# Setup and the first two steps of a graph network anew: one queue for the fetches, W1 split ahead of the first counts, the first u in a buffer of its own, W2 split in step 1

## Chip, core and metric

One core of a Trainium2 chip runs the whole program. The metric is the device time of one execution in microseconds.

## What is computed

Sixteen graphs of 512 nodes with 256 features, and a dense 512x512 adjacency each. For each graph, two hypergraph convolutions with a ReLU and a layer norm between them, a residual sum, and then a feed-forward layer whose operands are rounded to fp8:

```python
def hypergraph_conv(x, adj, W, b):
    H = (adj != 0).astype(x.dtype)
    w = adj.reshape(N, -1)[:, :C]
    xw = jnp.einsum('ncd,hd->nch', x, W)
    Dn = jnp.einsum('nce,ne->nc', H, w)
    Dn = jnp.where(Dn > 0, 1.0 / Dn, 0.0)
    Be = H.sum(axis=1)
    Be = jnp.where(Be > 0, 1.0 / Be, 0.0)
    m = Be[:, :, None] * jnp.einsum('nce,nch->neh', H, xw)
    return Dn[:, :, None] * jnp.einsum('nce,neh->nch', H, m) + b
...
u = layernorm(x)
h = layer_norm(relu(hypergraph_conv(u, adj, W1, b1)), gamma, beta)
x = x + u + hypergraph_conv(h, adj, W2, b2)
x = x + fp8_ffn(layernorm(x), ffn_weight)   # scales from the maxima over everything
```

## The kernel before

Every engine has one instruction stream, written out by hand, and takes its instructions in that order; semaphores tie the streams together. A step n works on three batches at once: the first convolution of batch n, the second convolution of batch n - 1, and the norm of the result of batch n - 2. There are 18 such steps, and then the feed-forward layer.

Values that go into TensorE are split into a high and a low fp16 part (`_hi`, `_lo`). In step n TensorE computes the edge sums of `u` with the 0/1 mask `H` (L880; an added column of ones gives the counts), the degree sums (L919) with the transposed mask `HT`, the node sums z (L932, L933), the product with W2 of batch n - 1 (L949 to L951), the product with W1 of batch n (L957 to L959), and, for batch n - 1, the second edge sums (`edge_sums2`, L967) and `outputs` (L979).

VectorE takes the statistics of x (`x_stats`, L576, and `x_aggregate`, L582), makes `u` (L594) and the mask (L600), inverts counts (`invert_count`, L604), writes the low parts (`m_low`, `z_low` L648), the first node degrees' inverse (`degrees`, L631 is `dinv1`), `scale_xw` (L658), `make_h` (L664), `m2_low` (L669). ScalarE writes the high parts (`u_high` L421, `m_high` L425, `z_high` L434, `r_high` L453, `m2_high` L457) and does `relu` (L448) and the squares for the variance (`square`, L429). GpSimd has the powers for the inverse deviations (`x_inverse_std` L311 and L313, `row_scale` L331 to L335, `h_inverse_std` L344 and L346), `u_low` (L318), `xw_low` (L359), `r_low` (L363), and `make_base` (L323 and L325), which adds the bias and the residual in place: x1 becomes x + u + b2, through u's own buffer. So u of the next batch waits for it (`base_done`).

SP's queue fetches x and adj, and transposes the mask (L251) and the activations (L258, L264) by DMA.

The setup stands ahead of step 0 and reaches into it. The weights come in fp32. W1 is transposed on TensorE (`transpose_w1`, L889), scaled by a power of two that comes from its maximum (`row_magnitudes` L686 to L691, `first_maxima` L871, `scale_w1` L708 to L714), and split into `w1_hi` (L471, ScalarE) and `w1_lo` (`finish_w1`, L719, VectorE). GpSimd multiplies W2 by gamma and by beta (`w2g` L369, `w2b` L372); ScalarE centres it and sums the bias (L476 to L486), and at the end of step 0 the same is done for W2 as for W1 (`w2_magnitudes` L724, `prepare_w2` L990 and L998, `scale_w2` L731 to L739, `split_w2` L491 and L494, `finish_w2` L743). `edge_weights` (L696 to L704) splits the first rows of adj into three bf16 parts. In VectorE's stream the setup reads:

```python
x_statistics(0)
make_u(0)
make_mask(0)
row_magnitudes()
edge_weights()
scale_w1()
x_statistics(1)
```

## Time and profile before

| | us |
|---|---|
| median of 3 runs | 511.23 (509.72 to 511.27) |
| the profiled execution | 511.72, span 509.6 |
| TensorE busy | 450.4 (88%) |
| VectorE busy | 400.4 (79%) |
| GpSimd busy | 372.6 (73%) |
| ScalarE busy | 297.1 (58%) |
| mean granted clock of TensorE | 0.961 |

All times of events are counted from the span's start. A granted clock of 1.00 is 2.4 GHz, 0.50 is 1.2 GHz. In timelines, a bracket at the end of a row tells how long the engine was idle before it and what released it; "x3" is a count of equal instructions merged into one row. SPq and ACTq are the engines' DMA issues.

### The profile page before, as it was taken

Reading aid. Unit: us, or ns where it says so; the run is one execution under the profiler, and the core shown is the slowest. Engines: PE = TensorE matmul, PEld = TensorE weight load, DVE = VectorE, ACT = ScalarE, POOL = GpSimd, SP = SyncE. Lnnn points to the kernel's source line nnn. Section 1 sums busy time; section 2 is a strip of 40 time slices with the busy share of each in tenths; the row PEclk is TensorE's granted clock in tenths of the full one; section 3 lists DMA queues with packets and bytes.
Section 4 is the critical chain, followed back from the end, with each engine's and each line's share of the span. In section 5 each row is a group of like instructions: output and inputs, shape, how many; then the busy total and the mean of one; then the engine's idle time right before and its main releaser. Section 6 shows DMA issues by size and latency. Waiting matters only on the chain.

```text
span 509.6 us, 9901 instructions
## 1 busy us (share of the span) xinstructions
PE 450.4 (88%) x3485; PEld 328.2 (64%) x3485; DVE 400.4 (79%) x1107; ACT 297.1 (58%) x643; POOL 372.6 (73%) x381
## 2 busy tenths in 40 slices
PE   3468999999999999999999999999999997828674
PEld 2325686767676768585868686868677776617562
DVE  4787778888888888887888888888887755368996
ACT  1258475757565756575857575858575765333330
POOL 3469687878796868687878787878787763118884
PEclk9788999999999999999999999999999998878996
DMA  8728364745463737382747384648443302002545
GB/s 282 225 51 197 89 152 122 136 116 134 92 159 75 168 60 177 71 181 52 185 71 189 72 188 84 167 108 151 121 86 56 73 21 64 1 0 82 202 170 206
DMA packets 111552, 61.62 MB, mean 121 GB/s; under 512 B 103808, under 2 KB 104704, under 8 KB 109456
## 3 DMA queue, kind: packets, MB, share of 16 engines
q1 hardware_dynamic: 110624, 59.79, 47.6%
q10 hardware_dynamic: 880, 1.21, 0.9%
q8 instruction: 27, 0.44, 0.4%
q14 instruction: 21, 0.17, 0.1%
HBM read 27.43 MB, written 8.39 MB: 70 GB/s over the span
## 4 chain that ended last, share of the span: by engine, by line
PE 64%; DVE 20%; ACT 6%; issue 4%; DMA 3%; POOL 1%; ACTq 0%; SPq 0%; POOLq 0%; DVEq 0%
PE banks L880 7%; PE banks L932 6%; PE banks L949 6%; PE banks L951 6%; PE banks L950 6%; PE banks L933 5%; PE banks L957 4%; PE banks L959 4%; PE banks L958 4%; PE banks L967 4%; PE banks L968 4%; PE banks L979 3%; PE banks L980 3%; DVE x L861 3%; DVE r_parts L856 3%
## 5 line engine op out<-in xcount | busy, mean ns | idle before, releaser
L363 POOL TENSOR_TENSOR r_parts<-h,r_parts 128x512 f16<-128x512 f32 x64 | 75.7, 1184 | 26.6 <-ACT r_parts L453 24.7
L438 ACT ACTIVATE v<-x,rows 128x256 f32<-128x256 f32 x64 | 34.6, 589 | 67.9 <-POOL rows L355 67.9
L949 PE MATMUL banks<-w_hi,rT_hi 128*128 128x256 f16 x256 | 70.5, 275 | 3.2 <-DMA rT_lo<-r_parts 3.1
L951 PE MATMUL banks<-w_hi,rT_lo 128*128 128x256 f16 x256 | 70.6, 276 | 0.0
L950 PE MATMUL banks<-w_lo,rT_hi 128*128 128x256 f16 x256 | 70.6, 276 | 0.0
L359 POOL TENSOR_TENSOR rT_lo<-rT_hi,rT_lo 128x512 f16<-128x512 f32 x32 | 37.3, 1166 | 37.5 <-ACT rT_lo L443 37.5
L967 PE MATMUL banks<-rT_lo,H 128*128 128x256 f16 x256 | 58.4, 277 | 2.3 <-POOL rT_lo L359 2.3
L880 PE MATMUL banks<-u_hi,H 128*128 128x257 f16 x256 | 57.8, 283 | 2.2 <-DVE H L600 2.2
L968 PE MATMUL banks<-rT_lo,H 128*128 128x256 f16 x256 | 58.4, 277 | 0.0
L425 ACT ACTIVATE m_hi<-banks,rows 128x256 f16<-128x256 f32 x64 | 28.9, 472 | 50.0 <-DVE rows L606 50.0
L979 PE MATMUL banks<-m_hi,HT 128*128 128x256 f16 x256 | 56.8, 273 | 0.0
L980 PE MATMUL banks<-m_lo,HT 128*128 128x256 f16 x256 | 56.8, 273 | 0.0
L932 PE MATMUL banks<-HT,m_hi 128*128 128x512 f16 x128 | 49.5, 387 | 7.9 <-DVE m_lo L610 7.5
L880 PE MATMUL banks<-u_lo,H 128*128 128x256 f16 x256 | 56.4, 276 | 0.0
L664 DVE SCALAR_TENSOR_TENSOR h<-banks,rows,b_all 128x512 f32<-128x512 f32 x64 | 45.4, 741 | 11.7 <-PE banks L959 11.6
L658 DVE SCALAR_TENSOR_TENSOR rT_hi<-banks,rows,beta_w 128x256 f32<-128x256 f32 x64 | 28.0, 480 | 32.2 <-PE banks L951 30.5
L957 PE MATMUL banks<-w_hi,z_hi 128*128 128x512 f16 x128 | 49.1, 384 | 4.5 <-DVE z_lo L648 4.5
L669 DVE SCALAR_TENSOR_TENSOR m_lo<-banks,rows,m_hi 128x256 f16<-128x256 f32 x64 | 30.7, 480 | 24.7 <-ACT m_hi L457 23.8
L958 PE MATMUL banks<-w_lo,z_hi 128*128 128x512 f16 x128 | 49.3, 385 | 0.0
L933 PE MATMUL banks<-HT,m_lo 128*128 128x512 f16 x128 | 49.2, 385 | 0.0
L959 PE MATMUL banks<-w_hi,z_lo 128*128 128x512 f16 x128 | 49.2, 384 | 0.0
L405 POOL TENSOR_TENSOR HT<-r_parts,H 128x512 bf16<-128x512 f32 x32 | 39.1, 1244 | 13.0 <-DVE r_parts L856 13.0
(160 smaller groups left out, 1210.2 us busy)
## 6 DMA issues: line engine op xcount, KB each, us to landing
v<-in_adj_dram SPq DMA_DIRECT2D x16, 1024.0 KB, 5.9
x<-in_x_dram SPq DMA_DIRECT2D x16, 512.0 KB, 6.7
out_dram<-x SPq DMA_DIRECT2D x16, 512.0 KB, 2.6
v<-in_L_gnn_W_dram SPq DMA_DIRECT2D x2, 512.0 KB, 11.5
rT_hi<-r_parts SPq DMA_TRANSPOSE x64, 3.2
rT_lo<-r_parts SPq DMA_TRANSPOSE x64, 2.4
b_all<-in_L_gnn_b_dram ACTq DMA_DIRECT2D x1, 256.0 KB, 6.9
v<-in_L_gnn_gamma_dram ACTq DMA_DIRECT2D x1, 256.0 KB, 7.9
```

The lines of the kernel that those rows point to most:

```text
L363: nc.gpsimd.tensor_tensor(r_lo[:, t, :], h[:, t, :], r_hi[:, t, :], ALU.subtract).then_inc(r_lo_done, 1)
L880: ins = nc.tensor.matmul(dst[:, 0:cols], mask[:, k, PART * j:PART * (j + 1)], moving, start=(k == 0 and not low), stop=(k == TILES - 1 and ...
L932: nc.tensor.matmul(z_bank(n, d)[:, :], m_hi[:, k, PART * d:PART * (d + 1)], HT[n % SLOTS][:, :, k, :], start=(k == 0), stop=False)
L933: ins = nc.tensor.matmul(z_bank(n, d)[:, :], m_lo[:, k, PART * d:PART * (d + 1)], HT[n % SLOTS][:, :, k, :], start=False, stop=(k == TILES ...
L949: nc.tensor.matmul(dst, rT_hi[:, t, k, :], w2_hi[:, k, :], start=(k == 0), stop=False)
L950: nc.tensor.matmul(dst, rT_hi[:, t, k, :], w2_lo[:, k, :], start=False, stop=False)
L951: ins = nc.tensor.matmul(dst, rT_lo[:, t, k, :], w2_hi[:, k, :], start=False, stop=(k == FT - 1))
L958: nc.tensor.matmul(a_bank(n, t)[:, :], hi, w1_lo[:, k, :], start=False, stop=False)
L967: nc.tensor.matmul(p2_bank(n, j)[:, 0:D], mask[:, k, PART * j:PART * (j + 1)], hi, start=(k == 0), stop=False)
L968: ins = nc.tensor.matmul(p2_bank(n, j)[:, 0:D], mask[:, k, PART * j:PART * (j + 1)], lo, start=False, stop=(k == TILES - 1))
L979: nc.tensor.matmul(o_bank(n, t)[:, 0:D], stationary, m_hi[:, k, :], start=(k == 0), stop=False)
L980: ins = nc.tensor.matmul(o_bank(n, t)[:, 0:D], stationary, m_lo[:, k, :], start=False, stop=(k == TILES - 1))
```

## The change

- SP fetches in this order: x and adj of batch 0, W1, the transposition of mask 0, W2, gamma, beta, x of batch 1, b1, adj of batch 1, the FFN weight, b2, x of batch 2. ScalarE's queue keeps only the edge rows, and ScalarE does one small activation early. In step 0 SP issues the transpositions of the high and the low part tile by tile in turn, ahead of the fetches of adj 2 and x 3.
- VectorE: the setup is x_statistics(0), make_u(0), make_mask(0), edge_weights, the maximum of W1, scale_w1, finish_w1. The maximum of the FFN weight goes to `w2_magnitudes`, that of b1 behind z_low of step 0. The statistics of x of batch 1 move into step 0, those of batch 2 into step 1 behind `z_low(1,1)`. `make_u(1)` moves ahead of `make_h(0,0)`, and w2's maxima ahead of `make_h(0,3)`.
- GpSimd: `x_inverse_std(1)` goes into step 0, `make_base(0)` to the end of step 0 (through `u_first`, a buffer inside `v`), `x_inverse_std(2)` ahead of `h_inverse_std(0)` in step 1, `make_base(1)` ahead of `xw_low(0,0)` in step 1.
- ScalarE: `split_w1` ahead of step 0, the sums of W2 between and behind the two `z_high` of step 0, `bias_through_w2` behind `r_high(0,0)`. `w2_hi`, the mean and all four squares of batch 0 stand in step 1 ahead of `z_high(1,0)`.
- TensorE: W1 is transposed ahead of the first edge sums, its maxima stand inside them; `prepare_w2` has one transposition more (the FFN weight's maximum).

```diff
...
+        u_first = v[:, 0, :, :]
...
+        def u_of(g):
+            return u_first if g == 0 else u[:, :, :]
...
@@ -266,20 +273,32 @@
             fetch_x(0)
             fetch_adj(0)
             sp.dma_start(w1_raw, W1.rearrange("(k p) d -> p k d", p=PART)).then_inc(w1_in, 16)
+            transpose_mask(0)
             sp.dma_start(w2_raw, W2.rearrange("(k p) f -> p k f", p=PART)).then_inc(w2_in, 16)
+            sp.dma_start(gamma_row, gamma.partition_broadcast(PART)).then_inc(gamma_in, 16)
+            sp.dma_start(beta_row, beta.partition_broadcast(PART)).then_inc(beta_in, 16)
             fetch_x(1)
-            transpose_mask(0)
+            sp.dma_start(b1_all[:, :], b1.partition_broadcast(PART)).then_inc(b1_in, 16)
             fetch_adj(1)
+            sp.dma_start(ffn_raw.rearrange("p (k d) -> p k d", k=DT), ffn_w.rearrange("(k p) d -> p k d", p=PART)).then_inc(ffn_in, 16)
+            sp.dma_start(b2_all[:, :], b2.partition_broadcast(PART)).then_inc(b2_in, 16)
             fetch_x(2)
+
+            def transpose_r(g, t):
...
             def step(n):
                 if live(n + 1):
                     transpose_mask(n + 1)
+                if n == 0:
+                    for t in range(TILES):
+                        transpose_r(n, t)
                 if live(n + 2):
                     fetch_adj(n + 2)
                 if live(n + 3):
                     fetch_x(n + 3)
-                if live(n):
+                if 0 < n < G:
...
+                nc.gpsimd.tensor_tensor(u_of(g), u_of(g), b2_all[:, :].unsqueeze(1).to_broadcast([PART, TILES, D]), ALU.add).then_inc(base_half, 1)
                 pool.wait_ge(base_half, g + 1)
-                nc.gpsimd.tensor_tensor(x1[:, g, :, :], x1[:, g, :, :], u[:, :, :], ALU.add).then_inc(base_done, 1)
+                nc.gpsimd.tensor_tensor(x1[:, g, :, :], x1[:, g, :, :], u_of(g), ALU.add).then_inc(base_done, 1)
...
@@ -367,18 +386,24 @@
             pool.wait_ge(w2_in, 16)
             pool.wait_ge(gamma_in, 16)
             nc.gpsimd.tensor_tensor(w2g, w2_raw, gamma_row.unsqueeze(1).to_broadcast([PART, DT, F]), ALU.mult).then_inc(w2g_done, 1)
-            x_inverse_std(1)
             pool.wait_ge(beta_in, 16)
             nc.gpsimd.tensor_tensor(w2b, w2_raw, beta_row.unsqueeze(1).to_broadcast([PART, DT, F]), ALU.mult).then_inc(w2b_done, 1)
             def step(n):
-                if live(n):
+                if 1 < n < G:
                     make_base(n)
+                if n == 0:
+                    x_inverse_std(1)
+                if live(n):
                     row_scale(n)
+                if n == 1:
+                    x_inverse_std(2)
                 if live(n - 1):
                     h_inverse_std(n - 1)
                 if live(n):
                     row_eps(n)
+                if n == 1:
+                    make_base(n)
...
-                if live(n + 2):
+                if n == 0:
+                    make_base(n)
+                elif live(n + 2):
                     x_inverse_std(n + 2)
...
@@ -409,16 +436,14 @@
         def _(act):
             act.wait_ge(edge_rows_zero, 1)
             act.dma_start(edge_rows[0:G, :], edge_w_dram).then_inc(edge_in, 16)
-            act.dma_start(b1_all[:, :], b1.partition_broadcast(PART)).then_inc(b1_in, 16)
-            act.dma_start(gamma_row, gamma.partition_broadcast(PART)).then_inc(gamma_in, 16)
-            act.dma_start(beta_row, beta.partition_broadcast(PART)).then_inc(beta_in, 16)
-            act.dma_start(b2_all[:, :], b2.partition_broadcast(PART)).then_inc(b2_in, 16)
-            act.dma_start(ffn_raw.rearrange("p (k d) -> p k d", k=DT), ffn_w.rearrange("(k p) d -> p k d", p=PART)).then_inc(ffn_in, 16)
+
+            act.wait_ge(ident_done, 1)
+            nc.scalar.activation(act_gate[:, 0:1], ident[:, 0:1], ACT.Copy)
...
+                    act.wait_ge(w1T_copied, k + 1)
                     nc.scalar.activation(w1_hi[:, k, :], w1T_raw[:, k, :], ACT.Copy, scale=w_mul[:, 0:1]).then_inc(w1_hi_done, 1)
...
+            def sum_w2(o):
+                act.wait_ge(w2g_done, 1)
+                nc.scalar.activation(w2g[:, o, :], w2g[:, o, :], ACT.Copy, accum_out=w2_sum[:, o:o + 1]).then_inc(w2_sum_done, 1)
+
             def centre_w2():
-                act.wait_ge(w2g_done, 1)
-                for o in range(DT):
-                    nc.scalar.activation(w2g[:, o, :], w2g[:, o, :], ACT.Copy, accum_out=w2_sum[:, o:o + 1]).then_inc(w2_sum_done, 1)
                 act.wait_ge(w2_sum_done, DT)
                 nc.scalar.activation(w2_neg_mean[:, :], w2_sum[:, :], ACT.Copy, scale=-1.0 / F).then_inc(w2_mean_done, 1)
                 act.wait_ge(w2_mean_done, 1)
...
-            def split_w2():
+            def evict_w2():
                 for q in range(PAIRS):
                     act.wait_ge(w2_T, q + 1)
                     nc.scalar.activation(w2T_raw[:, 2 * q:2 * q + 2, :].rearrange("p k d -> p (k d)"), w2T_banks[q], ACT.Copy).then_inc(w2T_copied, 1)
...
+            split_w1()
+
             def step(n):
                 if live(n):
                     for j in range(TILES):
                         m_high(n, j)
+                if n == 1:
+                    split_w2()
+                    negative_mean(0)
+                    square(0, 0)
+                    square(0, 1)
                 if live(n - 1):
                     square(n - 1, 2)
                     square(n - 1, 3)
-                if n == 0:
-                    split_w1()
+                if n == 1:
+                    act.wait_ge(sq_done, 2)
                 if live(n):
                     z_high(n, 0)
+                    if n == 0:
+                        sum_w2(0)
...
                 if n == 0:
+                    sum_w2(1)
                     centre_w2()
-                    bias_through_w2()
...
                 if live(n):
                     relu(n, 0)
                     r_high(n, 0)
+                if n == 0:
+                    bias_through_w2()
...
                 if live(n):
                     relu(n, 3)
                     r_high(n, 3)
+                if n == 0:
+                    evict_w2()
+                elif live(n):
                     negative_mean(n)
                     square(n, 0)
                     square(n, 1)
-                if n == 0:
-                    split_w2()
...
@@ -589,9 +630,10 @@
             def make_u(g):
                 dve.wait_ge(x_rstd_done, g + 1)
-                wait(dve, base_done, g)
+                if g > 1:
+                    dve.wait_ge(base_done, g)
...
@@ -681,11 +723,11 @@
                 nc.vector.scalar_tensor_tensor(x1[:, n - 1, t, :], o_bank(n, t)[:, 0:D], dinv2[(n - 1) % 2][:, t:t + 1], x1[:, n - 1, t, :],
                                                ALU.mult, ALU.add).then_inc(x1_done, 1)
-            def row_magnitudes():
+            def w1_magnitude():
                 dve.wait_ge(w1_in, 16)
                 nc.vector.tensor_reduce(w_amax[:, 0:1], w1_raw, AX.XY, ALU.max, apply_absolute_value=True).then_inc(amax_rows, 1)
-                dve.wait_ge(ffn_in, 16)
-                nc.vector.tensor_reduce(w_amax[:, 3:4], ffn_raw, AX.X, ALU.max, apply_absolute_value=True).then_inc(amax_rows, 1)
+
+            def b1_magnitude():
                 dve.wait_ge(b1_in, 16)
...
@@ -706,7 +748,6 @@
             def scale_w1():
                 dve.wait_ge(amax_T, 1)
                 link(nc.vector.tensor_reduce(w_amax_all[:, 0:1], amax_bank[:, 0:PART], AX.X, ALU.max))
-                link(nc.vector.tensor_reduce(w_amax_all[:, 3:4], amax_bank[:, PART:2 * PART], AX.X, ALU.max))
...
             def w2_magnitudes():
                 dve.wait_ge(w2c_done, DT)
                 nc.vector.tensor_reduce(w_amax[:, 1:2], w2g, AX.XY, ALU.max, apply_absolute_value=True).then_inc(w2_amax_rows, 1)
+                dve.wait_ge(ffn_in, 16)
+                nc.vector.tensor_reduce(w_amax[:, 3:4], ffn_raw, AX.X, ALU.max, apply_absolute_value=True).then_inc(w2_amax_rows, 1)
...
             def scale_w2():
                 dve.wait_ge(w2_amax_T, 1)
                 link(nc.vector.tensor_reduce(w_amax_all[:, 1:2], w2_amax_bank[:, 0:2 * PART], AX.X, ALU.max))
+                link(nc.vector.tensor_reduce(w_amax_all[:, 3:4], ffn_amax_early_bank[:, 0:PART], AX.X, ALU.max))
...
@@ -763,10 +807,10 @@
             x_statistics(0)
             make_u(0)
             make_mask(0)
-            row_magnitudes()
             edge_weights()
+            w1_magnitude()
             scale_w1()
-            x_statistics(1)
+            finish_w1()
...
                     degrees(n)
                     keep_binv(n)
                 if n == 0:
-                    finish_w1()
+                    for t in range(TILES - 1):
+                        x_stats(1, t)
...
                 if live(n):
                     z_low(n, 0)
+                if n == 0:
+                    x_stats(1, TILES - 1)
...
                 if live(n):
                     z_low(n, 1)
+                if n == 0:
+                    x_aggregate(1)
+                    b1_magnitude()
+                if n == 1:
+                    x_statistics(2)
...
                 if live(n + 1):
                     make_mask(n + 1)
+                if n == 0:
+                    make_u(n + 1)
...
                 if live(n):
                     make_h(n, 0)
-                if live(n + 1):
+                if 0 < n < G - 1:
                     make_u(n + 1)
                 if live(n):
                     make_h(n, 1)
                     make_h(n, 2)
+                if n == 0:
+                    w2_magnitudes()
+                if live(n):
                     make_h(n, 3)
-                if n == 0:
-                    w2_magnitudes()
                 for j in range(TILES):
                     if live(n - 1):
                         m2_low(n, j)
-                    if live(n + 2):
+                    if n > 0 and live(n + 2):
                         x_stats(n + 2, j)
-                if live(n + 2):
+                if n == 0:
+                    scale_w2()
+                elif live(n + 2):
                     x_aggregate(n + 2)
-                if n == 0:
-                    scale_w2()
                 if 2 <= n < 8:
                     round_ffn_weight(n - 2)
...
             def first_maxima():
-                pe.wait_ge(amax_rows, 2)
+                pe.wait_ge(amax_rows, 1)
                 pe.wait_ge(edge_copied, 1)
-                on_all_partitions(amax_bank[:, 0:PART], w_amax[:, 0:1])
-                on_all_partitions(amax_bank[:, PART:2 * PART], w_amax[:, 3:4]).then_inc(amax_T, 1)
+                on_all_partitions(amax_bank[:, 0:PART], w_amax[:, 0:1]).then_inc(amax_T, 1)
             def first_edge_sums():
+                transpose_w1()
                 pe.wait_ge(consts_done, 5)
                 pe.wait_ge(H_done, 1)
                 pe.wait_ge(u_hi_done, 1)
                 for j in range(TILES):
                     edge_sums(0, j, ("hi",), last=False)
-                transpose_w1()
+                    if j == 2:
+                        first_maxima()
                 pe.wait_ge(u_lo_done, 1)
                 for j in range(TILES):
                     edge_sums(0, j, ("lo",))
-                first_maxima()
...
             def prepare_w2():
-                pe.wait_ge(w2_amax_rows, 2)
-                pe.wait_ge(a_done, 1)
+                pe.wait_ge(w2_amax_rows, 3)
+                pe.wait_ge(a_done, 2)
+                on_all_partitions(ffn_amax_early_bank[:, 0:PART], w_amax[:, 3:4])
                 on_all_partitions(w2_amax_bank[:, 0:PART], w_amax[:, 1:2])
                 on_all_partitions(w2_amax_bank[:, PART:2 * PART], w_amax[:, 2:3])
```

## Rows read from the trace of the kernel before

**Rows 1.** Windows: start:end and length, busy us (instructions) per engine, clock, DMA, GB/s.
```profile
46.60:70.50 23.90, 23.88 (x192) 17.37 (x191) 17.64 (x49) 15.15 (x35) 17.21 (x17) 1.00 0.51 125
...
70.50:95.30 24.80, 24.80 (x203) 18.40 (x201) 20.18 (x66) 16.59 (x38) 20.25 (x21) 1.00 0.62 126
...
0.00:19.60 19.60, 7.84 (x62) 5.97 (x62) 9.53 (x31) 3.42 (x4) 6.50 (x15) 0.99 0.95 288
```

**Rows 2.** Chain that ended last: start us, us, what; from the span's start to 75.
```profile
4.05 11.83 DMA v<-in_L_ffn_weight_dram
...
32.85 0.45 PE banks L957
...
44.43 4.67 PE banks L880 x32
...
70.53 3.51 PE banks L880 x32
```

**Rows 3.** Timeline, setup and step 0: start us, us, engine, line, operation, count, idle before.
```profile
9.85 2.05 POOL L318 TENSOR_TENSOR u_lo<-u,u_hi 128x1024 f16<-128x1024 f32 x1 [2.59 <-ACT u_hi L421]
...
12.29 1.22 DVE L686 TENSOR_REDUCE rows<-v 128x1 f32<-128x1024 f32 x1 [2.47 <-DMA v<-in_L_gnn_W_dram]
...
17.54 0.24 DVE L698 CAST edge_w<-v 128x64 bf16<-128x64 f32 x1
...
18.71 0.28 DVE L708 TENSOR_REDUCE rows<-banks 128x1 f32<-128x128 f32 x1
...
19.93 0.15 DVE L713 TENSOR_SCALAR rows<-rows 128x1 f32<-128x1 f32 x1
...
20.53 1.06 DVE L576 BATCH_NORM_STATS2 rows<-x 128x6 f32<-128x256 f32 x3
...
21.93 0.13 DVE L604 TENSOR_SCALAR rows<-banks 128x1 f32<-128x1 f32 x1
...
24.59 1.32 ACT L471 ACTIVATE w_hi<-x,rows 128x512 f16<-128x512 f32 x2
...
28.43 0.60 ACT L434 ACTIVATE z_hi<-banks 128x512 f16<-128x512 f32 x1 [1.13 <-PE banks L933]
```

**Rows 4.** Line L251, first two mask transpositions: SP's ns min/median/max, then issue to landing.
```profile
L251 SPq DMA_TRANSPOSE HT<-H x2: 1979/3906/5832, 9.8 to 33.9; - x2
...
DMA to landing us min/median/max: 4.3/6.1/7.9
```

**Rows 5.** Timeline of VectorE and GpSimd around the first degrees and W1's low part.
```profile
25.65 2.35 POOL L323 TENSOR_TENSOR u<-u,b_all 128x1024 f32<-128x1024 f32 x1
...
25.94 2.08 DVE L631 TENSOR_SCALAR rows<-rows 128x4 f32<-128x4 f32 x1
...
28.01 3.49 DVE L719 SCALAR_TENSOR_TENSOR w_lo<-x,rows,w_hi 128x512 f16<-128x512 f32 x2
...
28.08 2.88 POOL L325 TENSOR_TENSOR x<-x,u 128x1024 f32<-128x1024 f32 x1
```

**Rows 6.** Timelines of step 0's z and of step 1, ScalarE, GpSimd and VectorE.
```profile
31.43 1.27 DVE L648 SCALAR_TENSOR_TENSOR z_lo<-banks,z_hi 128x512 f16<-128x512 f32 x2
...
50.60 0.71 ACT L429 ACTIVATE z_lo<-h,rows 128x512 bf16<-128x512 f32 x1
...
51.30 0.58 ACT L434 ACTIVATE z_hi<-banks 128x512 f16<-128x512 f32 x1
...
54.79 1.01 POOL L346 TENSOR_TENSOR rows<-rows 128x4 f32<-128x4 f32 x1
...
55.94 0.88 DVE L658 SCALAR_TENSOR_TENSOR rT_hi<-banks,rows,beta_w 128x256 f32<-128x256 f32 x2 [1.63 <-POOL rows L346]
...
56.73 1.22 DVE L600 TENSOR_SCALAR H<-v 128x2048 f16<-128x2048 f32 x1
...
60.44 1.86 DVE L594 TENSOR_SCALAR u<-x,rows 128x256 f32<-128x256 f32 x4
...
65.16 0.48 DVE L669 SCALAR_TENSOR_TENSOR m_lo<-banks,rows,m_hi 128x256 f16<-128x256 f32 x1 [0.75 <-ACT m_hi L457]
```

More of the change, by code:

```diff
@@ L393, in step @@
                         r_low(n, t)
-                if live(n + 2):
+                if n == 0:
+                    make_base(n)
+                elif live(n + 2):
                     x_inverse_std(n + 2)
@@ L491, in split_w2 @@
                     nc.scalar.activation(w2T_raw[:, 2 * q:2 * q + 2, :].rearrange("p k d -> p (k d)"), w2T_banks[q], ACT.Copy).then_inc(w2T_copied, 1)
+            def split_w2():
                 act.wait_ge(w2T_copied, PAIRS)
```

17 lines of the change are left out of this document (9 added, 8 removed).

## The prediction, made before the changed kernel was run

> **What bounds the kernel now.** I read the windows first. From 46.6 us on TensorE is busy in all of a stretch (23.88 of 23.90 us, then 24.80 of 24.80) at the full granted clock, and one batch takes 24.8 us [rows 1]. The code of steps 2 to 17 is not edited, so what the change is worth is settled ahead of the point where the edge sums of batch 2 begin: 70.53 us [rows 2]. I then read the chain of waits up to that point. It enters by the FFN weight's transfer (4.05 to 15.88), passes through VectorE's setup, reaches the first product with W1 at 32.85, the edge sums of batch 1 at 44.43 (they end at 49.10, called E below) and those of batch 2 at 70.53 [rows 2]. Last I read the timelines of the engines around these points. So the time after is 70.53 plus or minus what two stretches gain or lose: up to the first product with W1 (32.85, called P), and from P to the edge sums of batch 2, now 16.25 + 21.43 = 37.7 us.
>
> **Why P is late now.** VectorE takes W1's maximum at 12.29, then stands until 15.88 for the FFN weight, and comes to the first count only at 21.93 [rows 3]. From there it takes 10.9 us to P, and two collisions with GpSimd are in it. The first `dinv1`, four elements per partition, starts at 25.94 while GpSimd's `make_base(0)` runs (25.65 to 28.00), and takes 2.08 us. Of the pair of `w1_lo` (3.49 us together) the second waits until the other half of `make_base(0)` is over, and that half itself took 2.88 instead of 2.35 us because the first `w1_lo` was ahead of it [rows 5]. The rows show an exclusive turn: a VectorE tensor_scalar from SBUF to SBUF, or one with two SBUF inputs, and a GpSimd tensor operation wait for each other, and whoever waits gets in at the next boundary. Here it costs 1.9 + 2.1 us.
>
> **Setup, step by step.** Edits with one answer: the gate activation moves ScalarE's table load into idle time; `u_first` takes away a wait of `make_u(1)` that is long over; ScalarE's five small DMAs go to SP's queue. All 0.
> The first u and the first mask (done at 9.8) depend on x and adj of batch 0, which are still fetched first: 0. The transposition of the first mask is issued at 9.85 as before. It held SP for 5.83 us behind a full queue; the second one, behind an empty queue, took 1.98 and landed 4.3 us after its issue [rows 4], so here at 14.15. W2, gamma, beta, x1, b1, adj1, ffn, b2 and x2 are now queued behind it. At the 288 GB/s of the first 19.6 us [rows 1], W2 (0.52 MB) lands at 16.0, gamma (0.26) at 16.9, beta 17.8, x1 19.6, b1 20.5, adj1 (1.05) 24.1, all but gamma well ahead of their readers. Gamma's bounds are 15.9 and 17.9, one us either side.
> VectorE after the mask: the edge weights. The first copy comes from PSUM (0.2). The casts and subtractions behind it take from 17.54 to a little past the next operation's start at 18.71, 1.3 us [rows 3]. They would now start at 10.1, under GpSimd's `u_low(0)`, 9.85 to 11.90 [rows 3]. No row shows a cast against GpSimd; the cost lies between 0 and 1.8, and I take 1.8, since `dinv1` and `w1_lo` are the nearest rows [rows 5]. They end at 13.2. W1's maximum is 1.22, to 14.4; TensorE's transposition with both hand-overs 0.5; the scale chain runs from 18.71 to 20.08 now [rows 3], less 0.33 for the maximum that left it, so 1.04: 16.0. ScalarE's first `w1_hi` is 0.66 [rows 3]: 16.7. There `finish_w1` now stands ahead of the counts, so VectorE waits in it and every count behind it waits too.
> GpSimd's `w2g` (a 128x1024 operation, 2.35 us like the halves of `make_base` [rows 5]) starts when gamma lands, 16.9. It and `w1_lo` are ready within half a us of each other, and either order collides. VectorE first: `w1_lo` 0 to 17.4, `w2g` to 19.8, `w1_lo` 1 to 20.5. GpSimd first (16.4): `w2g` to 18.7, `w1_lo` 0 to 19.4, `w2b` to 21.7, `w1_lo` 1 to 22.4. The first count is then at 20.5 or 22.4 instead of 21.93.
> From the count to P: 10.9 now. Without the 1.9 of `dinv1` and without `w1_lo` on this path it is no longer VectorE that is late, though it has the x_stats of batch 1 there (the last three took 1.06 [rows 3]), but TensorE's node sums: the second `z_high` starts at 28.43, 6.5 after the first count [rows 3]. With it (0.6), the second `z_low` (0.64 [rows 6]) and the hand-overs that makes 7.9. P is 28.4 or 30.3; middle 29.3, a gain of 3.5 us (2.6 to 4.5). W1 landing early does not shorten this chain: its maximum is queued behind the edge weights. If W1 landed at 12.2 as now, the hi sums would be pushed back and TensorE's maxima by some 0.2.
>
> **From P to E.** Before `make_h(0,0)` VectorE now has x_aggregate, b1's maximum, the mask and u of batch 1 (0.4 + 0.9 + 1.2 + 1.9), so h starts at P + 4.4 instead of P + 2.7. The W2 maximum and FFN maximum go before the fourth h, which no longer holds them up. TensorE gets the maxima at P + 8.9 instead of P + 9.3, has one transposition more, and must wait for `u_low(1)`, now behind `bias_through_w2` on ScalarE, until P + 10.9. E comes out at P + 16.3 against 16.25: no gain, bounds 0.7 either way.
>
> **From E to batch 2: here it is given back.** ScalarE now has `split_w2` (1.15), the mean (0.2) and two squares more (0.71 each [rows 6]) between m_hi of batch 1 and `z_high(1,0)`, which moves from E + 2.2 (51.30 [rows 6]) to E + 4.95. Two z_high of 0.58, overlapped a little, and then the rest of two z_low (1.27 for a pair [rows 6]) bring it to E + 7.0, where VectorE runs `x_statistics(2)`, 1.85 us (1.4 of bn_stats by [rows 3], 0.45 of aggregation): E + 8.85. GpSimd has `x_inverse_std(2)` ahead of `h_inverse_std(0)`, each a sum of 0.2 and a power of 1.01 [rows 6] with hand-overs, 1.35 and 1.3: the first scaled xw can start at E + 11.6. Now it starts at 55.94, E + 6.84 [rows 6]. Behind it GpSimd has `row_eps`, then all of `make_base(1)`, 4.7 us, and only then `xw_low`. So xw_lo 0 (1.16) is there at E + 17.7 at the earliest and xw_lo 1 at E + 18.9. TensorE wants them at 63.5 (70.53 less two groups of 3.51 [rows 2]), E + 14.4. Without any collision edge_sums2 ends at 18.9 + 3.1 = E + 22.0 instead of E + 17.9, a loss of at least 4.0.
> Collisions: `make_mask(2)` (1.22 [rows 6]) is issued at E + 12.4, inside the first half of `make_base(1)` (11.9 to 14.2), runs to 15.4, and the second half is over at 17.75. `make_u(2)` needs that end, and its four parts (0.4 each) take turns with `xw_low`. It ends between 19.2 and 22.8, where now it ends at 62.30, E + 13.2. From the end of u to the first m2_lo it is 65.64 - 62.30 = 3.3 us now [rows 6], 3.6 with a `relu` that waits for its h; then the outputs (3.5) with m_hi pacing them, 4.1. That gives batch 2 at E + 26.9 to E + 30.5, against 21.43: a loss of 5.5 to 9.1. I take 7.3. The wait of TensorE for w2_lo (`make_base(0)` now ends at P + 19.3, and w2_lo slides from P + 20.0 to 20.7 or 21.0) lies under this loss.
>
> **Sum.** 511.72 (the profiled execution, span 509.6) - 3.5 + 0 + 7.3 = 515.5. The runs' median is 0.5 below the profiled execution, so 515.0.
>
> **What the skill adds.** `dinv1` took 2.08 us under GpSimd's operation [rows 5]. The Trainium skill ("SBUF — State Buffer", its section on the shared port pair) says that the pair is an exclusive lock held for a whole instruction, and lists casts, and two-input operations against a GpSimd operation that reads SBUF, among those that take it. By that rule the edge weights do lose their 1.8 us and the sum stays at 515.0; were it wrong for them, rival 1 below would gain.
>
> **The rivals.**
> 1 (faster, 507.3). The edge casts don't wait for `u_low(0)`. `w1_hi` is then ready at 14.85, both `w1_lo` are over at 16.2, before gamma can have landed, and the counts start there. `dinv1` waits for `w2b` until 21.5, P is 24.8, a gain of 8.0. If the mask of batch 2 also passes beside `make_base(1)`, step 1 loses 4.0 to 4.3: -3.9. It decides from `w1_hi` at 15.5. For it: no row shows a cast blocked. Against it: four-element operations were. 0.24.
> 2 (no change, 511.9). Gamma lands after 17.4, so both `w1_lo` pass ahead of `w2g`; counts at 18.1, `dinv1` behind `w2b` until 22.8, P at 26.2: -6.6 + 7.3 = +0.7. It needs a DMA rate 20% below the 288 GB/s. 0.18.
> 3 (the new order of fetches does nothing). W1's early landing gives 0, as worked out above; what moves P is the order on VectorE. That is inside the forecast.
>
> **How the numbers follow.** The forecast (515.0) has 0.58; its own range is 512.2 (4.5 gained, 5.5 lost) to 517.7 (2.6 and 9.1). With the 0.7 of P to E on top and rivals 1 (0.24) and 2 (0.18) inside down to their centres, the range is 507.0 to 518.5. 0.3% (1.5 us) is about what a measurement of this kernel can tell from no change. Faster: rival 1 and the low edge of rival 2, 0.25. Same: the rest of rival 2 and the low edge of the forecast, 0.18. Slower: 0.57.
>
> **What would show it.** In the trace after: the edge casts start at 10.1 but the first ends near 12.1; `w1_lo` takes over 2 us once or twice; the first count at 20 to 22.5; P at 28 to 30.5; E 16.3 later; x_stats of batch 2 just ahead of the first scaled xw at E + 11.6; the longest pause of TensorE in step 1 ends with `xw_low`; batch 2 some 29 us after E, at about 74. The prediction is wrong if the counts start before 18 (setup misjudged) or if batch 2 begins less than 25 us after E (`make_base(1)` not in the way).

## The result and the profile after

The changed kernel takes 509.24 us (median of 15 runs, 507.22 to 510.02), the kernel before 511.18 (15 runs): ratio 0.9947, interval 0.9924 to 0.9970. It is 0.5% faster, where 0.7% slower was forecast. The profiled execution took 510.02 us, the longest of the 15 (before 511.72), its span is 507.8 us (before 509.6), the mean granted clock 0.964 (0.961).

Windows of the kernel after (start:end and length, busy us and count of PE, PEld, DVE, ACT, POOL, clock, DMA share, GB/s). They answer to [rows 1]; the second is P to E, the third the last 12.9 us ahead of batch 2:

```profile
0.00:19.60 19.60, 8.86 (x62) 6.94 (x63) 12.56 (x40) 5.80 (x9) 5.48 (x15) 0.91 0.74 223
25.69:40.45 14.76, 12.35 (x78) 8.04 (x79) 12.61 (x36) 10.79 (x24) 11.49 (x12) 0.88 0.41 81
55.70:68.60 12.90, 9.03 (x67) 6.66 (x67) 10.80 (x25) 9.20 (x21) 10.20 (x8) 0.87 0.71 193
68.60:93.40 24.80, 24.80 (x203) 18.39 (x201) 20.60 (x66) 17.18 (x41) 20.51 (x22) 1.00 0.62 129
```

The chain that ended last, after (start us, us, what), answers to [rows 2]:

```profile
35.89 4.56 PE banks L935 x32
68.61 3.51 PE banks L935 x32
```

From 68.61 us on a batch takes 24.8 us with TensorE never idle, as before. The median, 509.24 us, lies inside the range of the prediction (507.0 to 518.5), which was drawn down that far for its two rivals; its own forecast ended at 512.2, and the direction that it held likeliest, slower, is not what came. The edge sums of batch 2 begin 1.9 us earlier (68.61 against 70.53 in [rows 2]), and the span is 1.8 us shorter. So the measuring point was well chosen. What stands ahead of it, from the rows:

| | before | after | forecast |
|---|---|---|---|
| P, first product with W1 | 32.85 | 25.69 | 28.4 or 30.3 |
| P to E | 16.25 | 14.76 | 16.3 |
| E to batch 2 | 21.43 | 28.16 | 26.9 to 30.5 |
| sum of the differences | | -7.16 - 1.49 + 6.73 = -1.92 | -3.5 + 0 + 7.3 = +3.8 |

The loss in step 1 is there as forecast. The gains ahead of it are 5.2 us larger. The timelines of the kernel after in the setup (start us, us, engine, line, operation, count, idle before), for [rows 3] and [rows 5]:

```profile
9.92 2.05 POOL L337 TENSOR_TENSOR u_lo<-v,u_hi 128x1024 f16<-128x1024 f32 x1 [2.59 <-ACT u_hi L446]
...
10.06 2.01 DVE L740 CAST edge_w<-v 128x64 bf16<-128x64 f32 x1
...
15.88 1.33 ACT L497 ACTIVATE w_hi<-x,rows 128x512 f16<-128x512 f32 x2 [4.90 <-DVE rows L754]
...
16.70 1.42 DVE L760 SCALAR_TENSOR_TENSOR w_lo<-x,rows,w_hi 128x512 f16<-128x512 f32 x2 [0.80 <-ACT w_hi L497]
18.04 0.15 DVE L646 TENSOR_SCALAR rows<-banks 128x1 f32<-128x1 f32 x1
...
18.29 2.35 POOL L388 TENSOR_TENSOR x<-v 128x1024 f32<-128x1024 f32 x1 [6.32 <-DMA v<-in_L_gnn_gamma_dram]
...
22.07 0.90 DVE L673 TENSOR_SCALAR rows<-rows 128x4 f32<-128x4 f32 x1
...
27.81 1.38 DVE L636 TENSOR_SCALAR u<-x,rows 128x256 f32<-128x256 f32 x4
```

The first edge cast is held until `u_low(0)` is over (2.01 us; without a neighbour it is 0.24, in cast_last below), `w1_hi` starts at 15.88: both as forecast. But GpSimd stands idle until 18.29 for gamma, and by then both `w1_lo` are over, 1.42 us for the two. The first count is at 18.04 (21.93 in [rows 3]). SP's issues, and then the landing of gamma by the source view of L278, say why:

```profile
12.01 0.97 SPq L277 DMA_DIRECT2D v<-in_L_gnn_W_dram  x1
13.02 0.48 SPq L278 DMA_DIRECT2D v<-in_L_gnn_gamma_dram  x1
```

```profile
DMA to landing us min/median/max: 5.1/5.1/5.1
```

Gamma lands at 13.02 + 5.1 = 18.1, W2 (4.2 us after its issue) at 16.2. The forecast was 16.9 and 16.0.

Step 1, timelines of VectorE, ScalarE and GpSimd after, for [rows 6]:

```profile
50.66 1.01 POOL L365 TENSOR_TENSOR rows<-rows 128x4 f32<-128x4 f32 x1
...
51.79 2.36 POOL L342 TENSOR_TENSOR u<-u,b_all 128x1024 f32<-128x1024 f32 x1
51.82 0.87 DVE L700 SCALAR_TENSOR_TENSOR rT_hi<-banks,rows,beta_w 128x256 f32<-128x256 f32 x2 [2.83 <-POOL rows L365]
52.61 2.62 DVE L642 TENSOR_SCALAR H<-v 128x2048 f16<-128x2048 f32 x1
54.23 3.21 POOL L344 TENSOR_TENSOR x<-x,u 128x1024 f32<-128x1024 f32 x1
57.40 2.32 POOL L378 TENSOR_TENSOR rT_lo<-rT_hi,rT_lo 128x512 f16<-128x512 f32 x2
57.55 3.80 DVE L636 TENSOR_SCALAR u<-x,rows 128x256 f32<-128x256 f32 x4 [0.88 <-POOL x L344]
```

The longest of TensorE's waits, 25 to 70 us, after (us in total, times, longest), and a piece of the chain that ended last:

```profile
PE banks L1022 <- POOL rT_lo L378: 2.9, 1, 2.9
```

```profile
58.62 2.73 DVE u L636 x3
```

The first scaled xw starts at 51.82, E + 11.4 (forecast 11.6, before 6.84). The mask of batch 2 collides with both halves of `make_base(1)` (2.62 instead of 1.22 us; the second half 3.21 instead of 2.35). `xw_low` starts only at 57.40. The longest pause of TensorE ends with it, and the four parts of `make_u(2)` take 3.80 us instead of 1.86. The chain itself does not pass through that pause. It goes through `make_base(1)` (to 57.45), `make_u(2)`, ScalarE and the first m2_lo to the outputs, which start at 64.74; TensorE has by then waited another 0.9 us for that m2_lo. So to take the pause away is not yet to gain it (base1_behind below).

### The profile page after: what moved, and what is told of

Its sections match the earlier page's. It is cut to its first block, busy times and chain, and to the rows that moved or that the text cites. A ratio compares the mean times of both kernels' runs of the same rounds, so it can differ in the third digit from the quotient of the medians.

```text
span 507.8 us, 9904 instructions
## 1 busy us (share of the span) xinstructions
PE 450.9 (89%) x3485; PEld 328.1 (65%) x3485; DVE 404.0 (80%) x1107; ACT 297.1 (59%) x644; POOL 371.8 (73%) x381
## 4 chain that ended last, share of the span: by engine, by line
PE 59%; DVE 22%; ACT 8%; issue 6%; POOL 4%; DMA 1%; POOLq 0%; SPq 0%; DVEq 0%; ACTq 0%
PE banks L935 6%; PE banks L987 6%; PE banks L1004 5%; PE banks L1006 5%; PE banks L1005 5%; PE banks L988 5%; PE banks L1022 4%; PE banks L1023 4%; PE banks L1014 3%; PE banks L1034 3%; PE banks L1013 3%; PE banks L1012 3%; PE banks L1035 3%; DVE x L916 3%; DVE r_parts L911 3%
## 5 line engine op out<-in xcount | busy, mean ns | idle before, releaser
L1022 PE MATMUL banks<-rT_lo,H 128*128 128x256 f16 x256 | 59.7, 281 | 5.2 <-POOL rT_lo L378 5.2
L1023 PE MATMUL banks<-rT_lo,H 128*128 128x256 f16 x256 | 59.6, 281 | 0.0
L711 DVE SCALAR_TENSOR_TENSOR m_lo<-banks,rows,m_hi 128x256 f16<-128x256 f32 x64 | 30.6, 480 | 24.8 <-ACT m_hi L482 24.0
L432 POOL TENSOR_TENSOR HT<-r_parts,H 128x512 bf16<-128x512 f32 x32 | 39.1, 1245 | 12.9 <-DVE r_parts L911 12.9
```

The costliest lines, as they stand in the source:

```text
L1022: nc.tensor.matmul(p2_bank(n, j)[:, 0:D], mask[:, k, PART * j:PART * (j + 1)], hi, start=(k == 0), stop=False)
L1023: ins = nc.tensor.matmul(p2_bank(n, j)[:, 0:D], mask[:, k, PART * j:PART * (j + 1)], lo, start=False, stop=(k == TILES - 1))
```

## The experiments

Two questions are open after the two traces. For the setup: did the gain come because gamma landed late, so that both `w1_lo` got through (this is what the expectation of w2_first calls C), or through the new order of work whatever gamma does? For step 1: do the 6.7 us come from the places of `x_statistics(2)`, the powers and `make_base(1)`, or from something else that the change moves there, such as ScalarE's `split_w2`, so that moving those items changes nothing? All numbers at a glance; the times and ratios are against runs of the kernel before on the same chip (511.18 us for after; 513.29 us, 23 runs, for w2_first, x2_step0, hstd_first and base1_behind; 512.65, 17 runs, for the others), E and batch 2 are of the profiled executions:

| run | median us (runs) | ratio | span | E | E to batch 2 | batch 2 |
|---|---|---|---|---|---|---|
| before | 511.18 (15) | 1 | 509.6 | 49.10 | 21.43 | 70.53 |
| after | 509.24 (15) | 0.9947 [0.9924, 0.9970] | 507.8 | 40.45 | 28.16 | 68.61 |
| w2_first | 513.48 (12) | 1.0006 [0.9981, 1.0031] | 513.0 | 45.41 | 28.16 | 73.57 |
| old_new1 | 515.94 (12) | 1.0049 [1.0028, 1.0070] | 513.9 | 50.00 | 26.58 | 76.58 |
| x2_step0 | 508.42 (6) | 0.9902 [0.9871, 0.9932] | 505.8 | 39.97 | 26.62 | 66.59 |
| hstd_first | 507.80 (6) | 0.9888 [0.9860, 0.9916] | 506.2 | 40.11 | 26.92 | 67.03 |
| base1_behind | 511.50 (12) | 0.9959 [0.9940, 0.9979] | 509.9 | 39.69 | 31.19 | 70.88 |
| cast_last | 508.74 (6) | 0.9905 [0.9876, 0.9933] | 506.3 | 39.18 | 28.17 | 67.35 |
| best2 | 504.38 (6) | 0.9828 [0.9799, 0.9856] | 502.5 | 39.23 | 24.28 | 63.51 |

The ratios of the different groups and the traces agree only to some 1.5 us: hstd_first is 3.0 us below after by the ratios, and 1.6 by its trace.

**w2_first: gamma lands earlier, everything else as after.**

```diff
-            transpose_mask(0)
             sp.dma_start(w2_raw, W2.rearrange("(k p) f -> p k f", p=PART)).then_inc(w2_in, 16)
+            transpose_mask(0)
```

> The changed kernel with W2 fetched ahead of the transposition of mask 0, so that gamma is the first transfer behind it and lands near 16.3 instead of 18.1. Theory C (the setup gained more than forecast only since gamma landed after both low parts of W1): GpSimd's product with gamma starts at about 16.3, ahead of the first low part of W1 (ready at 16.7), which then ends near 19.4, the second near 22.4; the first count at 22.4 instead of 18.0, the first product with W1 at 28 to 30.5 instead of 25.7, total 3 to 4.6 us longer. Rival D (early W1 and a warm TensorE made the gain): under 0.7 us.

Timelines of w2_first, GpSimd and VectorE:

```profile
16.17 2.34 POOL L388 TENSOR_TENSOR x<-v 128x1024 f32<-128x1024 f32 x1 [4.17 <-DMA v<-in_L_gnn_gamma_dram]
16.57 5.23 DVE L760 SCALAR_TENSOR_TENSOR w_lo<-x,rows,w_hi 128x512 f16<-128x512 f32 x2 [0.81 <-ACT w_hi L497]
...
21.73 0.14 DVE L646 TENSOR_SCALAR rows<-banks 128x1 f32<-128x1 f32 x1
```

Gamma lands two us earlier (4.17 us of waiting instead of 6.32), GpSimd is 0.4 us ahead of the first `w1_lo`, and the pair takes 5.23 instead of 1.42 us. P moves from 25.69 to 30.88, batch 2 by 5.0 us, the span by 5.2, and the ratio from 0.995 to 1.001. So the gain hung on gamma's landing: an operand that arrives two us earlier takes all of it away. Not all of the 5.2 us at P is the collision: the first count comes 3.7 us later (21.73 against 18.04), and the other 1.5 are node sums. TensorE stood idle for 4.4 us ahead of them and ran the first twelve of the sixteen at the 1.2 GHz level (0.59 to 0.63 us each); after, idle for 1.0 us, it ran all of them at the full clock (0.38). By the ratios, 1.0006 against 0.9947, the cost is 3.0 us; the two traces show more, and only 0.6 of that is their place among the runs (w2_first's is 1.35 us above its median, after's 0.8 above its own). It is also the case that the prediction described (P 30.3, batch 2 "at about 74"), though at P two misses cancel: the count is 0.7 us earlier than its 22.4, the way from there to P 9.15 us where it had 7.9.

**old_new1: the kernel before with step 1's new order alone.** The setup, the place of W2's split and `make_base(0)` are as before; `x_statistics(2)`, `x_inverse_std(2)` and `make_base(1)` go where the change puts them.

```diff
-                if live(n):
+                if n != 1 and live(n):
                     make_base(n)
+                if live(n):
                     row_scale(n)
+                if n == 1:
+                    x_inverse_std(2)
...
                 if live(n):
                     row_eps(n)
+                if n == 1:
+                    make_base(n)
...
                     z_low(n, 1)
+                if n == 1:
+                    x_statistics(2)
```

> The kernel before, with only the order of step 1 changed as in the changed kernel: statistics and power of x of batch 2 in step 1, make_base(1) ahead of xw_low. Theory A (that order costs 6 to 7 us in the changed kernel): here z_low is 1.8 us earlier, since W2's split and the first two squares stay in step 0, so the cost is a bit smaller, 4.5 to 6 us: batch 2 begins at 75 to 76.5 instead of 70.5, ratio to before about 1.010. Rival B (the cost is ScalarE's): under 1 us, ratio 1.000 to 1.002.

Waits of TensorE up to 75 us and timeline of VectorE in old_new1:

```profile
PE banks L974 <- POOL rT_lo L359: 2.7, 2, 2.2
```

```profile
60.58 2.62 DVE L605 TENSOR_SCALAR H<-v 128x2048 f16<-128x2048 f32 x1
...
65.52 3.80 DVE L599 TENSOR_SCALAR u<-x,rows 128x256 f32<-128x256 f32 x4 [0.88 <-POOL x L325]
```

The mask's 2.62 us, `make_u`'s 3.80 us and the pause ending with `xw_low` come back in the old kernel. E to batch 2 grows by 26.58 - 21.43 = 5.2 us of the 6.7 that the change loses. The remaining 1.6 are not in these moves; `split_w2` and the squares on ScalarE and `make_base(0)`, which this run leaves at their old places, are what is left to cause them; no run tells these apart. The median rose by only 3.3 us, a ratio of 1.005 where about 1.010 was expected. In the profiled execution E is 0.9 later as well (the FFN weight landed at 17.12 instead of 15.88), which makes 6.05 at batch 2, but the span grew by 4.3. The part that comes back is in the tail of the last step; windows of 25 us at the same distance from batch 15's edge sums, old_new1 and then before:

```profile
431.32:456.32 25.00, 16.37 (x128) 13.24 (x128) 11.12 (x36) 7.21 (x16) 6.63 (x12) 0.93 0.10 23
```

```profile
425.02:450.02 25.00, 18.03 (x128) 14.12 (x128) 11.12 (x36) 6.63 (x14) 5.48 (x11) 0.86 0.10 23
```

The same 128 matmuls take 1.7 us less at a granted clock of 0.93 than at 0.86. So this stretch can give or take 1.7 us by its clock, and no edit near it explains that.

**x2_step0: statistics and deviation of batch 2 in step 0.**

```diff
-                if n == 1:
-                    x_statistics(2)
...
                 if n == 0:
+                    x_statistics(2)
                     scale_w2()
...
-                if n == 1:
-                    x_inverse_std(2)
...
                 if n == 0:
+                    x_inverse_std(2)
                     make_base(n)
```

> The changed kernel with the statistics of x of batch 2 back at the end of step 0 (VectorE ahead of scale_w2, x_inverse_std(2) ahead of make_base(0) on GpSimd). Theory A (step 1 loses time by a chain: statistics of x 2, its power, the power for h, make_base(1), xw_low): the first scaled xw starts at 48.6 instead of 51.8, make_base(1) runs 48.7 to about 54.7 and still stands ahead of xw_low; batch 2 begins some 2.8 us earlier (2 to 4), at about 65.8. Rival B (the loss is ScalarE's: W2's split and four squares ahead of z_high): batch 2 at 68.6 as now, at most 0.5 us earlier.

Timeline of GpSimd in x2_step0:

```profile
43.16 3.44 POOL L344 TENSOR_TENSOR x<-x,v 128x1024 f32<-128x1024 f32 x1
46.58 0.30 POOL L350 TENSOR_SCALAR rows<-rows 128x4 f32<-128x4 f32 x1
```

h's power starts at E + 8.7 instead of E + 10.2, and batch 2 comes 2.0 us earlier: the low end of what was expected. (E itself is 0.5 earlier by the clock of TensorE, as shown below, and that is not passed on: `z_low` of step 1 starts at 46.12, after at 45.95. So for this run and the next two batch 2 is the column to read, and not E to batch 2.) The rest went into a new collision. `x_inverse_std(2)` pushes `make_base(0)` back by 1.7 us, its second half then comes behind a w2_lo of 1.28 us that got its turn first (3.44 instead of 2.36 us), and `row_scale` is the one that h waits for (46.58 against 43.82).

**hstd_first: h's deviation ahead of that of x2.**

```diff
-                if n == 1:
-                    x_inverse_std(2)
                 if live(n - 1):
                     h_inverse_std(n - 1)
+                if n == 1:
+                    x_inverse_std(2)
```

> The changed kernel with h_inverse_std(0) ahead of x_inverse_std(2) on GpSimd in step 1. Theory A: h's power at 47.8, scaled xw right behind the statistics at 49.0 instead of 51.8, but make_base(1) still has to wait for the power of x 2 and starts only some 0.6 earlier: batch 2 about 1.7 us earlier (1 to 2). If the late h alone were the cause and make_base(1) were not: 2.8 us. Rival B: 0.

Timeline of VectorE in hstd_first:

```profile
49.09 0.84 DVE L700 SCALAR_TENSOR_TENSOR rT_hi<-banks,rows,beta_w 128x256 f32<-128x256 f32 x2
49.85 1.21 DVE L642 TENSOR_SCALAR H<-v 128x2048 f16<-128x2048 f32 x1
55.96 3.80 DVE L636 TENSOR_SCALAR u<-x,rows 128x256 f32<-128x256 f32 x4 [2.68 <-POOL x L344]
```

One swap gives 1.6 us (1.7 expected). The scaled xw starts as soon as the statistics are over (49.09), and the mask passes ahead of `make_base(1)` in 1.21 us instead of 2.62. Now `make_u(2)` waits 2.68 us for `make_base(1)`: GpSimd's queue is the bound, not VectorE's.

**base1_behind: `make_base(1)` behind `xw_low`, the second u in a buffer of its own.**

```diff
-                if n == 1:
-                    make_base(n)
...
                     xw_low(n - 1, 1)
+                if n == 1:
+                    make_base(n)
...
-                if g > 1:
+                if g > 2:
                     dve.wait_ge(base_done, g)
```

> The changed kernel with make_base(1) behind both xw_low of step 1, and u of batch 1 in a buffer of its own so that make_u(2) does not wait for it. Theory A: the first scaled xw stays at 51.8, xw_low 0 ends near 55.0 instead of 58.6, edge_sums2 loses its pause of 2.9 us; make_u(2) now takes turns with make_base(1), so the outputs gain less: batch 2 at 65.0 to 66.6, 3 us earlier (2 to 3.6). Rival B: under 0.5 us.

Timelines of base1_behind and its waits of TensorE:

```profile
54.95 6.34 DVE L636 TENSOR_SCALAR u<-x,rows 128x256 f32<-128x256 f32 x4
55.11 1.25 POOL L378 TENSOR_TENSOR rT_lo<-rT_hi,rT_lo 128x512 f16<-128x512 f32 x1 [0.51 <-ACT rT_lo L468]
56.33 2.39 POOL L342 TENSOR_TENSOR v<-v,b_all 128x1024 f32<-128x1024 f32 x1
58.80 2.35 POOL L344 TENSOR_TENSOR x<-x,v 128x1024 f32<-128x1024 f32 x1
```

```profile
PE banks L1034 <- DVE m_lo L711: 5.0, 1, 5.0
```

Windows from the first of the outputs to batch 2, base1_behind and then after:

```profile
64.69:70.88 6.19, 6.18 (x34) 4.50 (x35) 3.54 (x14) 4.69 (x14) 5.03 (x6) 0.58 0.37 85
```

```profile
64.74:68.61 3.87, 3.85 (x34) 3.13 (x35) 3.53 (x14) 3.81 (x12) 2.81 (x3) 1.00 0.30 68
```

This was missed by five us: 3 us earlier was expected, batch 2 came 2.3 later. Two things are in it. The wait of TensorE for `xw_low` is gone, as intended. But `make_u(2)` is free to start at 54.95 and gets a turn only between GpSimd's operations: four parts of 0.4 us take 6.34, and the second `xw_low` and both halves of `make_base(1)` pass in between (1.25 + 2.39 + 2.35). So u ends at 61.29, as good as in after (61.35), and everything behind it on VectorE (three `make_h`, then `m2_low`) comes no earlier: the outputs start at 64.69, after at 64.74. The expected gain is gone there. The 2.3 us lost on top are clock: TensorE, with its work for `xw_low` done early, stands idle for 5.0 us, and then the same 34 matmuls take it 6.18 us at a granted clock of 0.58 instead of 3.85 at 1.00. Whether u waits for `base_done` or takes turns with `make_base(1)`, it ends at the same time.

**cast_last: the edge casts behind W1's scale.**

```diff
                 nc.vector.tensor_copy(edge_cols, edge_psum).then_inc(edge_copied, 1)
+
+            def split_edge_weights():
                 dve.wait_ge(edge_copied, 1)
...
             scale_w1()
+            split_edge_weights()
             finish_w1()
```

> The changed kernel with the casts of the edge weights behind W1's scale, so that they don't wait 1.8 us for u_low(0); W1's low parts and the counts come 2.0 us earlier (first count near 16.0). If only the waits of this chain counted, the first product with W1 and all behind it would be 2.0 us earlier. By the turns of VectorE and GpSimd: the first degree's inverse now waits for the product with gamma (to 20.6), and the next four-element operation of VectorE for the product with beta (to about 23), where it ends now: first product with W1 at 25.2 to 25.9 as now, total 0 to 0.5 us shorter.

Timelines of cast_last, VectorE, GpSimd and TensorE:

```profile
13.66 0.24 DVE L742 CAST edge_w<-v 128x64 bf16<-128x64 f32 x1
...
16.17 0.15 DVE L646 TENSOR_SCALAR rows<-banks 128x1 f32<-128x1 f32 x1
...
20.21 0.24 DVE L673 TENSOR_SCALAR rows<-rows 128x4 f32<-128x4 f32 x1
20.37 0.15 DVE L657 TENSOR_SCALAR rows<-rows 128x4 f32<-128x4 f32 x1
20.39 2.36 POOL L390 TENSOR_TENSOR x<-v 128x1024 f32<-128x1024 f32 x1
...
20.15 0.63 PE L991 MATMUL banks<-HT,m_lo 128*128 128x512 f16 x1
```

Away from `u_low(0)` the cast takes 0.24 us. The counts come 1.9 us earlier (16.17), and both four-element operations get in ahead of `w2b`. But seven node sums in a row run at the 1.2 GHz level (0.61 to 0.63 us each; 0.38 after), so P is 1.0 earlier (24.66) and batch 2 1.3. From E on nothing changes (28.17 against 28.16). Both sums of the expectation miss this: 2.0 by the waits alone, and 0 to 0.5 by the turns, which had P at 25.2 to 25.9. The turns did not cost what was expected, because `dinv1` came ready at 20.2, shortly before the product with gamma ended (20.42).

**best2: cast_last and x2_step0 together, and GpSimd's order repaired.** `make_base(0)` is split, its halves stand behind `row_eps(0)` and at the end of step 0, ahead of `x_inverse_std(2)`; VectorE's `degrees(0)` and `keep_binv(0)` move behind `z_low(0,1)`.

```diff
+                if n == 0:
+                    first_base_half()
...
                 if n == 0:
-                    make_base(n)
+                    first_base_end()
+                    x_inverse_std(2)
...
                 if n == 0:
                     x_aggregate(1)
+                    degrees(0)
                     b1_magnitude()
+                    keep_binv(0)
```

> Cast_last and x2_step0 together, with the degrees of step 0 and the four-element operation behind them moved past z_low(0,1), and make_base(0) in two halves, one behind row_eps(0) and one at the end of step 0 in place of both. Turns of VectorE and GpSimd then meet less: first product with W1 at 23.2 instead of 25.7, W2's low part free of make_base(0), h's power at E + 6 instead of E + 11, batch 2 some 24 us after E instead of 28: at about 62 instead of 68.6, total 6.5 us below the changed kernel (4.5 to 7), ratio to before 0.982. Had the turns no part in it: 2 + 2 = 4 us.

Timelines of VectorE and GpSimd in best2:

```profile
48.36 1.75 DVE L651 TENSOR_SCALAR H<-v 128x2048 f16<-128x2048 f32 x1 [0.78 <-DMA v<-in_adj_dram]
49.12 3.22 POOL L344 TENSOR_TENSOR x<-x,u 128x1024 f32<-128x1024 f32 x1
...
52.29 2.32 POOL L386 TENSOR_TENSOR rT_lo<-rT_hi,rT_lo 128x512 f16<-128x512 f32 x2
52.44 3.81 DVE L645 TENSOR_SCALAR u<-x,rows 128x256 f32<-128x256 f32 x4 [0.88 <-POOL x L344]
```

504.38 us, 1.7% under the kernel before (interval 1.4 to 2.0%), and below every other kernel here. h's power starts at E + 6.3, E to batch 2 is 24.28: of the 6.7 us that step 1 gave back, 3.9 are recovered. What is left are the same collisions, of the second half of `make_base(1)` with the mask (3.22 us instead of 2.35) and of `make_u(2)` with both `xw_low` and an `r_low` (3.81 us), and, newly, a mask that waits 0.78 us for its adjacency. The expectation holds for the total (4.5 to 7 us below the changed kernel; the span is 5.3 shorter, and by the ratios it is 6.1 us) but not for the setup: P is at 24.50, not 23.2, and eight of the sixteen node sums run at the 1.2 GHz level again (0.61 to 0.63 us). Batch 2 comes at 63.51 instead of 62. The run has four edits at once, and only those of cast_last and x2_step0 have a run of their own.

## Why the prediction was wrong, by its own steps

**The failed step is the size of gamma's landing** ("At the 288 GB/s of the first 19.6 us ... gamma (0.26) at 16.9 ... bounds are 15.9 and 17.9"). It landed at 18.1. The transposition (4.4 us after its issue) and W2 (16.2, 16.0 forecast) came about as worked out; what was mis-sized is the 0.9 us from W2 to gamma, which took 1.9. A mean rate over many transfers in flight was used there for one broadcast row, and SP's issues had no term. W2's issue, the first behind the transposition, took 0.97 us where the next two take 0.48 and 0.43, so gamma is issued 1.0 us behind W2; and it then takes 5.1 us to land, where in w2_first, issued at 12.01 with no W2 in front, it takes 4.0. The first 19.6 us moved only 223 GB/s, where 288 were assumed. With that rate the prediction's own sum gives 14.15 + 0.78 MB / 223 GB/s = 17.65, past the 17.4 at which the order turns, but short of the 18.1; so the rate alone is not the whole of it. With a landing after 17.4 both `w1_lo` pass alone. That is rival 2, which had 0.18, and up to P its numbers hold: counts 18.1 (measured 18.04), `dinv1` behind `w2b` until 22.8 (22.97), P 26.2 (25.69), a gain of 6.6 (7.16). w2_first shows the other side of the fork, and there the forecast's own P comes out near (30.3 forecast, 30.88 measured, by the two misses that cancel). So the mechanism was right, and one transfer decided which branch of it ran. The turning point of 17.4 lay inside the prediction's own bounds for gamma (15.9 to 17.9), half a us from its centre, and yet the branch behind it got only 0.18. Neither of its two signs of being wrong came: the counts start at 18.04, just not before 18, and batch 2 28 us behind E.

**P to E: 0 forecast, -1.5 measured.** The order of events is as worked out, but two terms were too large. The first h starts 3.4 us behind P (29.11) where 4.4 was worked out: u of batch 1 met only GpSimd's four-element operations and took 1.38 us (1.9 forecast), and the aggregation was all but over at P. By relu, `bias_through_w2` and `u_high(1)` this reaches `u_low(1)`, which ends at P + 10.05 instead of P + 10.9: 0.85 us. The edge sums behind it took 4.56 us (4.67 before, [rows 2]) where the prediction leaves 5.4 up to E without a row for them: 0.7 us. No clock was considered in this term. The windows of P to E, before and then hstd_first, which has the code of after in this stretch:

```profile
32.85:49.10 16.25, 13.96 (x77) 8.61 (x78) 11.73 (x39) 11.64 (x26) 12.42 (x12) 0.79 0.83 187
```

```profile
26.25:40.11 13.86, 10.87 (x78) 7.20 (x79) 11.81 (x34) 10.66 (x23) 10.58 (x12) 1.00 0.40 79
```

The clock alone is worth 0.9 us here. At a granted clock of 1.00 the stretch takes 13.86 us, in hstd_first, x2_step0 and base1_behind alike, and 14.76 in after at 0.88. The edge sums start 10.2 us behind P in both hstd_first and after, and then take 3.67 and 4.56 us. Only 0.4 of the 0.9 us are passed on: `z_low` of step 1 starts 19.89 us behind P in hstd_first and 20.26 in after. What the clock cost the kernel before, at 0.79 and with another order of work, no run shows. Without the 1.5 us, rival 2's sum (+0.7) would have come out close to no change; with it, the earlier P and 0.6 less of loss the kernel is faster.

**E to batch 2: right.** 7.3 forecast in 5.5 to 9.1, 6.73 measured. By its own steps: scaled xw at E + 11.6 (11.4), `make_mask(2)` inside the first half of `make_base(1)` (it was), `xw_low` 0 at E + 17.7 at the earliest (about 18.1), the end of u between E + 19.2 and 22.8 (20.9), batch 2 at E + 28.7 (28.16). The prediction named `xw_low` as the end of TensorE's longest pause, and it is; it took batch 2 from the end of u, and there the chain passes. old_new1 reproduces 5.2 of the 6.7 without the new setup.

**The edge casts: right.** Blocked for 1.8 us by `u_low(0)`, as taken from `dinv1`'s row and against rival 1. The Trainium skill ("SBUF — State Buffer", its section on the shared port pair) lists casts among the operations that can take the lock, if their operands meet the conditions of its two-port modes. The trace agrees for this one: a cast of 64 elements per partition takes 2.01 us here and 0.24 in cast_last. Rival 1's price for them (1.8 us earlier) is seen in cast_last too: 1.9 at the counts, of which 1.3 reach batch 2.

**The sum.** Forecast -3.5 + 0 + 7.3 = +3.8 on 511.72; the rows give -7.16 - 1.49 + 6.73 = -1.92, and the spans -1.8. Of the 5.7 us between them 3.7 are the setup, 1.5 P to E and 0.6 step 1. What stays open is why a single small transfer lands as late as gamma did, and the 1.6 us of step 1 that old_new1 does not bring back.

## What to carry to other kernels

Where two engines lock each other out and are ready within half a microsecond of each other, ask what time of arrival turns the order around, and price both sides; bound that arrival by a single transfer's own issue and landing, not by a mean rate. A short operation on the path is cheap only if no long operation of the locking engine is queued beside it, so a series of short ones wants a place where the other engine is idle; a wait for the other engine's work to end gained nothing here (u ended at 61.35 with it, at 61.29 without). A pause of TensorE is only worth what the chain behind it can use, and it can cost clock afterwards, as the 2.3 us of base1_behind show. When work is moved to clear one stretch, list every instruction of it at its new place on each queue: here statistics, a power and a base of 1.9, 1.3 and 4.7 us gave back most of a 7.2 us gain (5.2 of it by old_new1), and a better order, together with the edge casts out of the way, gives 1.7%.

## What the runs showed that was not expected

- VectorE and GpSimd take turns instruction by instruction. Four parts of `make_u(2)`, 1.38 us together for batch 1 in after, beside four-element operations of GpSimd only, took 3.80 us beside three GpSimd operations of 1.2 (two `xw_low`, one `r_low`) and 6.34 beside one of 1.25 and two of 2.4. Each of the later parts waits for a whole operation of GpSimd, so the time goes with the number of turns and with the length of what gets in between (3.5 and 6.0 us in total), and hardly with the length of the short ones.
- Two short instructions can get in at one boundary: in cast_last `dinv1` and `keep_binv` (20.21 and 20.37) take 0.24 and 0.15 us at the boundary of two products of GpSimd (the second starts at 20.39), where in after `dinv1` alone took 0.90.
- The clock moves between stretches without an edit. Windows of 2 us, first after and then hstd_first, whose setup is the same:

```profile
20.00:22.00 2.00, 1.92 (x8) 0.54 (x8) 1.70 (x9) 0.66 (x2) 2.00 (x2) 1.00 1.02 392
```

```profile
20.00:22.00 2.00, 2.00 (x6) 0.71 (x5) 1.70 (x9) 0.69 (x2) 2.00 (x2) 0.50 0.97 359
```

  After has the 1.2 GHz level (0.50) from 14 to 16 us, in the edge sums, where VectorE's `w1_lo` covers it, and the full 2.4 GHz in the node sums, which are on the path; hstd_first has it the other way round, and its P is 26.3 instead of 25.7. In hstd_first TensorE had stood idle for 2.2 us ahead of its node sums, in after for 1.0. Of the three runs with the setup of after and another step 1, hstd_first and x2_step0, with the first seven or eight node sums at the lower level, reach P at 26.25 and 26.11, base1_behind, with all at the full clock, at 25.83. So some half a us of the 7.16 gained at P is the luck of the clock.
- A landing can be too early: with the product with gamma starting at 16.2 instead of 18.3, batch 2 began 5.0 us later.
